# Pairwise dot products of 2048 batches: 32-column Gram products with one batch to a partition, and four load slots

### What does this kernel compute?

```python
# x: (2048, 64, 128) float32
_IU, _JU = np.triu_indices(64, k=1)
gram = jnp.einsum('bfd,bgd->bfg', x, x)   # 64 x 64 products per batch
return gram[:, _IU, _JU]                  # the 2016 above the diagonal
```

### Which lines change?

Batches that share a group of 128 are now assigned so that each 32-partition quarter of the output holds 32 of them. A Gram matrix is made by two products with 32 columns of weights each: rows 0 to 31 against all 64, and rows 32 to 63 against 32 to 63. Four batches use the four 32-partition quarters. After the block transpose one partition holds one batch whole (96 x 32 values), GpSimd packs all of it, and a store is one DMA of 128 whole output rows. ScalarE only moves transposes, half a unit at a time. Load slots go from eight to four and TensorE's loop body from eight units to four. The first load is not split, and the end is divided between VectorE, ScalarE and GpSimd in another way.

```diff
-    XS, TS, XTS, GS, QS = 8, 4, 4, 4, 2
+    XS, TS, XTS, GS, QS = 4, 4, 4, 4, 2
-    PBODY = 2 * GU
+    PBODY = XS
+    Q = P // BLK
+    M = UB // Q
+    GU = BLK // M
+    J = F + HF
...
-    x_units = x.rearrange("(u b) (g t) d -> u (b g) (t d)", b=UB, t=FPP)
-    out_stores = out.rearrange("(s g b h) n -> s h b g n", g=SG, b=BLK, h=2)
+    x_units = x.rearrange("(s q u m) (g t) d -> s u (m g) q (t d)", q=Q, u=GU, m=M, t=FPP)
+    out_groups = out.rearrange("(s p) n -> s p n", p=P)
...
-                pack(pool, nc.gpsimd.tensor_copy, packed, n * NP, s, 0, SG, MIXED)
+                pack(pool, nc.gpsimd.tensor_copy, packed, n * NP, n % QS, MIXED)
-                for half in range(2):
-                    store_half(pool, stored[s], turn, s, 0, SG, half)
+                store(pool, stored[n % QS], n, 0, 0, NOUT)
...
-                for m in range(PAIRS):
-                    for h in range(2):
-                        xb = xt_sb[:, k % XTS, (2 * m + h) * F:(2 * m + h + 1) * F]
-                        last = nc.tensor.matmul(gram_ps[h * F:(h + 1) * F, k % GS, :, m], xb, xb,
-                                                start=True, stop=True)
+                for m in range(M):
+                    for j0, i0 in ((0, 0), (F, HF)):
+                        for q in range(Q):
+                            c = (q * M + m) * F
+                            last = nc.tensor.matmul(products(k)[q * BLK:(q + 1) * BLK, j0:j0 + F - i0, m],
+                                                    xt_sb[:, k % XTS, c + i0:c + i0 + HF],
+                                                    xt_sb[:, k % XTS, c + i0:c + F], start=True, stop=True)
...
-                dst = xt_sb[:, k % XTS, :].rearrange("d (h c t) -> d h c t", h=2, t=FPP)
-                nc.scalar.copy(dst, xt_ps[:, b:b + 2, :, :].rearrange("d h t c -> d h c t")).then_inc(moved, 2)
+                    for half in range(2):
+                        act.wait_ge(transposed, 2 * (turn * XTS + k) + half + 1)
+                        if half == 0 and not (known(turn) and turn == 0):
+                            act.wait_ge(grams, (turn - 1) * XTS + k + 1)
+                        dst = xt_sb[:, k, :].rearrange("d (q h c t) -> d h q c t", q=Q, h=2, t=FPP)
+                        src = xt_ps[:, (2 * k + half) % TS, :, :].rearrange("d t (c q) -> d q c t", q=Q)
+                        nc.scalar.copy(dst[:, half, :, :, :], src).then_inc(moved, 1)
...
-                nc.vector.tensor_copy(gram_sb[:, g % 2, :, m:m + PAIRS], gram_ps[:, k % GS, :, :]).then_inc(evicted, 1)
+                    nc.vector.tensor_copy(gram_sb[:, g, :, k * M:(k + 1) * M], products(k)).then_inc(evicted, 1)
...
-                nc.vector.transpose(square[:, s, a, 0:HF * F].rearrange("p (j i) -> p j i", j=F),
-                                    gram_sb[:, g % 2, :, :]).then_inc(swapped, 1)
+            def swap(g, j0, j1, done):
+                nc.vector.transpose(square[:, g, j0 * HF:j1 * HF].rearrange("p (j i) -> p j i", j=j1 - j0),
+                                    gram_sb[:, g, j0:j1, :]).then_inc(done, 1)
```

More of the change, by code:

```diff
@@ L12, in build @@
     HF = F // 2
+    Q = P // BLK
     FPP = 8
     UB = P * FPP // F
+    M = UB // Q
+    GU = BLK // M
+    UNITS = B // UB
+    GROUPS = UNITS // GU
     HP = P // 2
[L19 to L27, removed]
-    XS, TS, XTS, GS, QS = 8, 4, 4, 4, 2
-    BODY = QS * SU
-    TURNS = UNITS // BODY
-    BG = BODY // GU
-    PBODY = 2 * GU
+    J = F + HF
+    XS, TS, XTS, GS, QS = 4, 4, 4, 4, 2
+    BG = QS
+    TURNS = GROUPS // BG
+    PBODY = XS
     STEP = TS // 2
     PTURNS = UNITS // PBODY
[L38 to L41, removed]
+    WARM, N = 3, 512
+    assert GU % XS == GU % XTS == PBODY % XS == PBODY % XTS == PBODY % GS == 2 * PBODY % TS == 0
+    assert PBODY % STEP == GU % GS == 0
+    assert UNITS == PTURNS * PBODY and GROUPS == TURNS * BG
     N0 = sum(F - 1 - i for i in range(HF))
-    N1 = NOUT - N0
-    SQ = HF * F + HF
+    SQ = J * HF + HF
     def rows_of(half, first, end):
@@ L55, in build, with place @@
     LOWER = rows_of(1, 0, HF - 2) + [(1, HF - 2, 1)]
[L57 to L62, removed]
-    x_units = x.rearrange("(u b) (g t) d -> u (b g) (t d)", b=UB, t=FPP)
-    out_stores = out.rearrange("(s g b h) n -> s h b g n", g=SG, b=BLK, h=2)
+    MIXED = [piece for pair in zip(UPPER, LOWER) for piece in pair] + UPPER[len(LOWER):]
+    NP = len(MIXED)
+    CUT = 17
+    UP_A = rows_of(0, 0, CUT - 1) + [(0, CUT - 1, 1)]
+    UP_B = rows_of(0, CUT, HF - 1) + [(0, HF - 1, 1)]
+    def place(half, i):
+        return sum(F - 1 - r for r in range(half * HF + i))
+    x_units = x.rearrange("(s q u m) (g t) d -> s u (m g) q (t d)", q=Q, u=GU, m=M, t=FPP)
+    out_groups = out.rearrange("(s p) n -> s p n", p=P)
     with ExitStack() as ctx:
@@ L75, in build @@
         xt_sb = sb("xt_sb", [P, XTS, UB * F])
[L76 to L79, removed]
+        gram_sb = sb("gram_sb", [P, 2, J, BLK])
+        square = sb("square", [P, QS, SQ])
+        rows = sb("rows", [P, QS, NOUT])
         ident = sb("ident", [P, P])
-        zeros = sb("zeros", [P, P])
+        zeros = sb("zeros", [P, N])
         xt_ps = ctx.enter_context(nc.psum_tensor("xt_ps", [P, TS, FPP, HP], fp32))
-        gram_ps = ctx.enter_context(nc.psum_tensor("gram_ps", [P, GS, F, PAIRS], fp32))
+        gram_ps = ctx.enter_context(nc.psum_tensor("gram_ps", [P, GS, N], fp32))
         ident_zeroed = sem("ident_zeroed")
@@ L88, in build @@
         padded = sem("padded")
-        loaded_head = sem("loaded_head")
         loaded = [sem(f"loaded{s}") for s in range(XS)]
@@ L94, in build @@
         moved = sem("moved")
+        evicted = sem("evicted")
         grams = sem("grams")
-        evicted = sem("evicted")
         swapped = sem("swapped")
+        swapped_low = sem("swapped_low")
         packed = sem("packed")
-        packed_first = sem("packed_first")
-        packed_up = sem("packed_up")
-        packed_low = [sem(f"packed_low{a}") for a in range(SG)]
+        packed_a = sem("packed_a")
+        packed_b = sem("packed_b")
         stored = [sem(f"stored{s}") for s in range(QS)]
-        stored_last = sem("stored_last")
+        stored_low = sem("stored_low")
+        stored_a = sem("stored_a")
+        stored_b = sem("stored_b")
         block = ctx.enter_context(nc.Block())
@@ L109, in known, with products, store, pack @@
             return isinstance(turn, int)
[L111 to L117, removed]
-            for h in range(2):
[L119 to L123, removed]
+        def products(k):
+            return gram_ps[:, k % GS, 0:J * M].rearrange("p (j m) -> p j m", m=M)
+        def store(eng, done, n, half0, i0, end):
+            c = slice(place(half0, i0), end)
+            eng.dma_start(out_groups[n, :, c], rows[:, n % QS, c]).then_inc(done, 16)
+        def pack(eng, copy, done, before, s, pieces):
             for n, (half, i, count) in enumerate(pieces):
-                if only is not None and n not in only:
-                    continue
-                rows, j0 = ((upper, 0), (lower, HF))[half]
                 same = [m for m in range(n) if pieces[m][0] == half]
@@ L132, in pack @@
                     eng.wait_ge(done, before + same[-1] + 1)
[L133 to L138, removed]
+                width = F - 1 - half * HF - i
+                start = s * SQ + (half * F + i + 1) * HF + i
+                src = bass.AP(square[:, :, :].tensor, start, [[QS * SQ, P], [HF + 1, count], [HF, width]])
+                at = place(half, i)
+                dst = rows[:, s, at:at + count * width].rearrange("p (r j) -> p r j", r=count)
                 copy(dst, src).then_inc(done, 1)
@@ L148, in _ @@
             pool.wait_ge(padded, 1)
[L149 to L154, removed]
-                pack(pool, nc.gpsimd.tensor_copy, packed, n * NP, s, 0, SG, MIXED)
-                if n == STORES - 2:
-                    break
-                pool.wait_ge(packed, (n + 1) * NP)
-                pool.wait_ge(packed_first, (n + 1) * NF)
-                for half in range(2):
-                    store_half(pool, stored[s], turn, s, 0, SG, half)
-            pool.wait_ge(swapped, GROUPS - 1)
-            pool.wait_ge(stored[QS - 1], (TURNS - 1) * 64)
-            pack(pool, nc.gpsimd.tensor_copy, packed, (STORES - 1) * NP, QS - 1, 0, SG - 1, UPPER)
+            for n in range(GROUPS - 1):
+                pool.wait_ge(swapped, n + 1)
+                if n >= QS:
+                    pool.wait_ge(stored[n % QS], n // QS * 16)
+                pack(pool, nc.gpsimd.tensor_copy, packed, n * NP, n % QS, MIXED)
+                pool.wait_ge(packed, (n + 1) * NP)
+                store(pool, stored[n % QS], n, 0, 0, NOUT)
+            n = GROUPS - 1
+            pool.wait_ge(swapped_low, 1)
+            pool.wait_ge(stored[n % QS], n // QS * 16)
+            pack(pool, nc.gpsimd.tensor_copy, packed, n * NP, n % QS, LOWER)
+            pool.wait_ge(packed, n * NP + len(LOWER))
```

(119 more changed lines are left out.)

### Where does the old version spend its time?

The page is one execution under the profiler, slowest core; times in us unless marked ns, Lnnn a source line. Parts: engine busy times, 40 slices in busy tenths (PEclk is TensorE's granted clock), DMA queues, the critical chain, the costliest instruction groups (busy, mean ns, idle before and its releaser), DMA issues.

```text
span 231.6 us, 14918 instructions
## 1 busy us (share of the span) xinstructions
PE 210.1 (91%) x6154; PEld 199.6 (86%) x6154; DVE 159.0 (69%) x179; ACT 171.4 (74%) x236; POOL 173.1 (75%) x499
## 2 busy tenths in 40 slices
PE   6677899999999999999999999999999999999700
PEld 5676899999999999999999999999999999999700
DVE  0127477788786767677787767676778767666992
ACT  0563379696978877796969787787959597777882
POOL 1000077898979797989979797979889796979980
PEclk9999999999999999999999999999999999999975
DMA  6999689999999999999999999999999999998075
GB/s 173 405 413 377 205 285 348 361 378 390 391 417 413 415 413 413 414 407 416 413 408 397 416 409 413 409 416 413 411 373 375 418 389 415 366 404 231 6 200 156
DMA packets 22878, 83.80 MB, mean 362 GB/s; under 512 B 3152, under 2 KB 3856, under 8 KB 22864
## 3 DMA queue, kind: packets, MB, share of 16 engines
q1 hardware_dynamic: 19184, 69.06, 76.9%
q0 software_dynamic: 3584, 14.45, 17.6%
q10 hardware_dynamic: 96, 0.13, 0.2%
HBM read 67.11 MB, written 16.52 MB: 361 GB/s over the span
## 4 chain that ended last, share of the span: by engine, by line
PE 82%; DMA 8%; ACT 4%; issue 3%; SPq 1%; ACTq 0%
PE gram_ps L222 52%; PE xt_ps L204 31%; DMA x_sb<-x 8%; ACT lower L139 3%; ACT upper L139 1%; ACT xt_sb L260 0%; SPq L178 0%; SPq L174 0%; SPq L173 0%; ACTq L132 0%; SPq L177 0%; ACTq L269 0%; ACTq L257 0%
## 5 line engine op out<-in xcount | busy, mean ns | idle before, releaser
L260 ACT COPY xt_sb<-xt_ps 128x1024 f32<-128x1024 f32 x128 | 123.5, 1016 | 48.4 <-issue 36.3
L222 PE MATMUL gram_ps<-xt_sb 128*64 128x64 f32 x4096 | 134.9, 224 | 3.5 <-issue 3.5
L222 PEld LDWEIGHTS gram_ps<-xt_sb 128*64 128x64 f32 x4096 | 125.7, 138 | 8.1 <-issue 3.8
L308 DVE COPY gram_sb<-gram_ps 128x512 f32<-128x512 f32 x128 | 82.0, 676 | 61.8 <-PE gram_ps L222 61.8
L139 POOL COPY upper<-square 128x216 f32<-128x216 f32 (+7 forms) x197 | 91.5, 464 | 30.0 <-DVE square L318 28.7
L204 PE MATMUL xt_ps<-ident,x_sb 64*128 64x64 f32 x2048 | 80.9, 228 | 3.9 <-DMA x_sb<-x 3.7
L204 PEld LDWEIGHTS xt_ps<-ident,x_sb 64*128 64x128 f32 x2048 | 71.7, 141 | 9.6 <-issue 5.1
L318 DVE STREAM_TRANSPOSE square<-gram_sb 128x2048 f32<-128x2048 f32 x32 | 74.0, 2311 | 5.0 <-ACT upper L139 2.3
L139 POOL COPY lower<-square 128x124 f32<-128x124 f32 (+3 forms) x240 | 69.7, 290 | 3.7
L139 ACT COPY upper<-square 128x252 f32<-128x252 f32 (+4 forms) x75 | 44.0, 587 | 1.1
L120 POOL DMA_DIRECT2D out<-upper x28 | 15.0, 540 | 18.2 <-ACT upper L139 18.2
(11 more groups left out here) (3 smaller groups left out, 0.3 us busy)
## 6 DMA issues: line engine op xcount, KB each, us to landing
x_sb<-x SPq DMA_DIRECT2D x127, 512.0 KB, 8.9
out<-upper POOLq DMA_DIRECT2D x28, 380.0 KB, 6.1
out<-lower POOLq DMA_DIRECT2D x28, 124.0 KB, 7.3
out<-upper SPq DMA_DIRECT2D x2, 380.0 KB, 3.9
out<-upper SPq DMA_DIRECT2D x4, 190.0 KB, 2.6
x_sb<-x SPq DMA_DIRECT2D x2, 256.0 KB, 3.0
out<-lower SPq DMA_DIRECT2D x2, 124.0 KB, 3.7
out<-lower SPq DMA_DIRECT2D x2, 62.0 KB, 2.0
```

Source lines behind the costliest of these rows:

```text
L222: last = nc.tensor.matmul(gram_ps[h * F:(h + 1) * F, k % GS, :, m], xb, xb, start=True, stop=True)
L260: nc.scalar.copy(dst, xt_ps[:, b:b + 2, :, :].rearrange("d h t c -> d h c t")).then_inc(moved, 2)
L308: nc.vector.tensor_copy(gram_sb[:, g % 2, :, m:m + PAIRS], gram_ps[:, k % GS, :, :]).then_inc(evicted, 1)
```

### How fast was the old version?

| | |
|---|---|
| time, median of 3 runs | 233.78 us (232.93 to 234.13) |
| profiled execution: time, span | 233.38 us, 231.6 us |
| TensorE matmul busy | 210.1 us (91%), 6154 instructions |
| TensorE weight load busy | 199.6 us (86%) |
| VectorE busy | 159.0 us (69%) |
| ScalarE busy | 171.4 us (74%) |
| GpSimd busy | 173.1 us (75%) |
| DMA | 83.80 MB, mean 362 GB/s |
| chain that ended last | PE 82%, DMA 8%, ACT 4% |

### What happened to the run time?

Change in run time: +15.8%.

| | before | after |
|---|---|---|
| time, median | 233.81 us | 270.79 us |
| profiled execution: time, span | 233.38, 231.6 us | 270.75, 269.0 us |
| ratio, 95% interval | | 1.158 (1.154 to 1.162) |
| TensorE matmul busy | 210.1 us (91%) | 203.9 us (76%) |
| mean granted clock | 0.982 | 0.938 |

The change made the kernel 37 us slower.

A forecast was written before the change was run, and what follows sets the result against it. TensorE and DMA bound the kernel before almost equally; after the change DMA would set the pace. 203 (DMA bytes) + 5 (four slots) + 3 (start) + 10 (end) = 221 us, range 209 to 250.

The forecast's parts named there:

- the forecast 1.59 us a unit: DMA traffic: a unit's load and share of the stores, 0.65 MB, take 1.59 us at 412 GB/s.
- four slots hurt; I give this 5 us: Load slots: with four, a 1 MB store makes TensorE wait for late loads; 5 us in all.
- The start: Beginning of the kernel: a term of about 3 us in the sum.
- 203: DMA over the kernel: unchanged bytes, 83.6 MB at 412 GB/s, take 203 us.
- The shorter Gram products: TensorE: 768 column slots per unit instead of 1024; if concurrency holds, Gram falls from 0.97 to about 0.73 us.
- The strongest rival: TensorE: about 30 ns per pass whatever its width, 2.5 us a unit, about 330 us in all; slower 0.34.
- That DMA would set the pace: Steady part: TensorE's unit falls to 1.35 us, so DMA binds at 412 GB/s, 203 us.
- The end: Last swap and packing, shared by three engines: shrinks from 15 us to about 10.

### Why was the prediction wrong?

**The main cause is the four load slots.** Put alone into the kernel before, four slots took it from 234.2 us to 282.7 us and more. In the changed kernel, with TensorE's loop of eight units held, eight slots in place of four took 284.4 us down to 245.9 us. From before to after the runs make a chain: 234.2 us; 245.9 us with the new layout on eight slots and a loop of eight; 284.4 us with four slots; 270.8 us with the loop of four.

**How four slots cost it.** A slot turns once in four units. After the change a unit took 1.94 us, so a turn took 7.8 us. A load needed 5.9 us (median) from issue to landing, which leaves 1.9 us in which the slot waits to be transposed and is transposed. To keep the forecast 1.59 us a unit, a turn would have to be 6.4 us and a load would have to land in some 4.5 us (an estimate, with the 1.9 us kept). With nearly all store bytes taken away loads still took 5.0 us, and a unit 1.66 us. DMA was not at its limit of bytes: it moved 333 GB/s from 80 to 200 us, where the kernel before had moved 406 and the changed kernel with eight slots moved 399. That it lacked requests is argued from this; its engines still counted as busy for 0.92 of the time.

**The step that failed: "four slots hurt; I give this 5 us".** The mechanism was named (a load lands too late, a 1 MB store makes TensorE wait), and its size was off by a factor of six to nearly eight. From 48 us on, 107.4 units (128 less 1652 / 80, the 1658 passes of the first 48 us without six of the warm-up) took 209.2 us, up to the last pass at 257.2 us. At 1.59 us they would have taken 170.7 us. So this stretch lost 38.5 us. With eight slots (and the loop of eight) a unit still took 1.66 us there, so some 31 us of the loss (209.2 less 107.4 x 1.66) go with the slots, and the rest was DMA's own pace, forecast at 1.59 us. The forecast set a landing time of 8.9 us against the 5 us between freeing a slot and needing it, by which nearly every load would be late, and then charged the lateness only now and then, at a store. There was no slack for that: a late load was followed by no catching up, since the next load into a slot waits for the transposes that free it.

**The start was the second term off: forecast 3 us, measured 15.** In the first 48 us TensorE did 20.7 units, worth 32.8 us at 1.59 us. The kernel before did 22.0 units there ((1064 - 10) / 48), so its trace already had a loss of 13 us that the forecast did not read. Some 4 of the 15 us belong to the slots: a wait of 2.73 us for a load, up to 45.29 us, and slower passes behind it (128 Gram passes in 2.79 us in place of 1.8). The change also lengthened TensorE's warm-up products, from 2.50 to 5.49 us, which the account of the change leaves out; the first Gram pass came at 8.81 us in both kernels, so that cost nothing. With these two terms the sum is 203 + 38.5 + 15 + 11.8 (the end) = 268 us; the span was 269.0. All are parts of that one span, so this is an account and no check.

**The shorter Gram products: right in kind, half in size.** From the start of the Gram passes to the next transposes, 128 passes of two units took 1.71 to 1.81 us, 0.86 to 0.91 us a unit; before, 64 passes took 2.02 us, 1.01 us a unit. The forecast was 0.97 to 0.73. Had only two products run side by side as before, 64 passes of 48 columns on average would have taken some 1.5 us a unit (an estimate from the 1.01 us of 32 passes of 64 columns), which speaks for more than two. The strongest rival, about 30 ns for every pass whatever its width, was wrong: 1.81 us / 128 is 14 ns. TensorE could take a unit in 1.48 us (two in the 2.96 us from 125.57 to 128.53 us). That this was worth nothing is seen with eight slots: there DMA at a share of 1.02 and 399 GB/s held a unit at 1.69 us.

**That DMA would set the pace: right with eight slots only.** With them the kernel took 245.9 us, still 12 us above before. By 48 us it had done 17.3 units ((1390 - 6) / 80) where the kernel before had done 22.0; 4.7 units at the 1.61 us that they took before are 7.6 us. The remaining 110.7 units took 1.66 us each, to the last pass at 231.6 us, 5.5 us more in all. The loss at the start goes mostly with TensorE's code, which is longer (80 passes a unit in place of 48): TensorE's gaps that end 1.3 to 1.5 us after a packet of the instruction queue sum to 10.3 us there and to 3.5 us before. So with eight slots and the loop of eight the change was not faster either: what it saved was TensorE time beside a full DMA queue, and it paid at the start. The order of the loads has no share in this: with eight slots and loads in one stretch of memory the time was 246.2 us.

**The end: nearly right.** Forecast 10 us, measured 11.8 us from the last pass (257.2 us) to the end (269.0 us); before it was 13.0 us (218.6 to 231.6). The rows after, of the last pass, the two swaps and the packing by GpSimd:

```profile
256.43 0.79 PE L203 MATMUL gram_ps<-xt_sb 128*32 128x32 f32 x54 [0.72 <-issue]
...
257.87 3.44 DVE L271 STREAM_TRANSPOSE square<-gram_sb 128x1024 f32<-128x1024 f32 x2
259.18 4.91 POOL L133 COPY rows<-square 128x62 f32<-128x62 f32 x16 [3.41 <-DVE square L271]
```

**Left open.** Why TensorE's loop of four units beats the loop of eight by 13 us with four slots. The gaps in the first trip explain some 4 us (8.3 us with the loop of eight, 4.2 us with four). From 80 to 200 us a unit took 1.94 against 2.04 us at a granted clock of 0.97 against 0.90, but the profile of the loop of eight is of the execution of 289.5 us, not of the one of 284.4. Eight slots with a loop of four was not tried, so whether the new layout can be faster at all is open.

The Trainium skill (DMA: Bandwidth & Descriptors, Anatomy of one DMA — SWDGE (gpsimd) path) gives a DMA that GpSimd issues about 2 us plus its bytes at 436 GB/s. For a store of 1008 KB, which GpSimd issues, that makes an estimate of 4.4 us; beside the loads the stores took 7.6 us (median). The loads are issued by SyncE, and that fit is not stated for them; carried over all the same, it makes an estimate of 3.2 us for a load of 512 KB. Loads ran beside one another here, and the medians were 5.0 us without store traffic and 5.9 us with it. Four slots planned by the 3.2 us would look sufficient, and the measurements decide that they are not.

### What carries over to other kernels?

Count slots by the time of a turn: slots x the wanted time of a unit must cover the landing time under the full load of the queue, stores included, plus the time that the slot is held. The landing time in a trace with deep slots is inflated by the queue, but the one to plan with is not that of a quiet queue either: here 8.9 us with eight slots became 5.9 us with four, and 4.5 us would have been needed. Where two resources were both full, shortening one gained nothing here, and the cut in the buffering between them cost over 30 us.

### What did the runs show of the hardware that was not expected?

A wait of a few microseconds can cost twice, when the clock falls behind it. TensorE's timeline in the kernel before with four slots, around a wait for a load:

```profile
110.53 2.09 PE L222 MATMUL gram_ps<-xt_sb 128*64 128x64 f32 x64
112.54 0.72 PE L204 MATMUL xt_ps<-ident,x_sb 64*128 64x64 f32 x16
115.54 0.81 PE L204 MATMUL xt_ps<-ident,x_sb 64*128 64x64 f32 x16 [2.29 <-DMA x_sb<-x]
116.29 3.49 PE L222 MATMUL gram_ps<-xt_sb 128*64 128x64 f32 x64
...
120.86 2.08 PE L222 MATMUL gram_ps<-xt_sb 128*64 128x64 f32 x64
```

After a wait of 2.29 us the same 64 passes took 3.49 us in place of 2.09, and in the step after it were back at 2.08 us. The stretches within these three Gram groups (busy us and passes by engine; the clock is the third number from the end) show the granted clock between:

```profile
110.50:112.50 2.00, 2.00 (x68) 1.95 (x64) 0.69 (x1) 2.00 (x3) 2.00 (x6) 1.00 1.03 384
115.60:119.60 4.00, 4.00 (x80) 3.88 (x80) 0.69 (x1) 2.08 (x3) 2.28 (x10) 0.57 0.91 345
120.90:122.90 2.00, 2.00 (x66) 1.92 (x65) 0.81 (x2) 1.84 (x3) 0.00 (x0) 1.00 0.64 238
```

It is 1.00, then 0.57, so mostly 1.2 GHz in place of 2.4, then 1.00 again. The profile after shows it too: after a wait of 2.73 us up to 45.29 us, 128 Gram passes took 2.79 us in place of 1.8, at a clock of 0.50 (1.2 GHz) from 45 to 49 us. The length of one wait does not settle it: behind two short waits, 1.35 and 0.54 us, 128 passes from 92.22 us took 2.70 us at a clock of 0.50, and behind one of 2.28 us up to 247.22 us they took 1.71 us at a clock of 1.00. The mean granted clock was 0.98 in the profile before, 0.94 after the change.

In the first trip through its code TensorE stood still until 1.3 to 1.5 us after a 16 KB packet of the instruction queue had ended, five times with eight slots and the loop of eight (10.3 us in all) and twice in the kernel before (3.5 us).

Passes with 32 columns of weights, four products on four quarters of the output, were issued at 14 ns each (128 in 1.81 us). The Trainium skill (TensorEngine Tiling (Array Packing), Instruction Overhead) gives each matmul about 60 cycles of overhead, so that one with a free size of 1 takes as long as one with 60, an estimate from that page of 25 ns at 2.4 GHz. If a pass counts as the page's matmul, the measurement differs for these four quarters, and it decides; a whole fp32 product, two passes, took 28 ns.
